# Batch 15's second tile scaled on ScalarE head by head, and 128-column idle products in the first scan's waits

## The diff under test

DVE no longer multiplies the second tile of the last batch by its reciprocal deviations (128 x 512 in one instruction). ACT does it in its slot of batch 15, right after it has made these deviations, in eight instructions of 128 x 64, each with its own scale per row. And in the three waits of the first scan PE's idle products are 128 columns wide instead of 512: 76, 16 and 16 instructions (9,728, 2,048 and 2,048 columns) instead of 6, 4 and 4 (3,072, 2,048 and 2,048 columns).

```diff
@@ -612,6 +612,11 @@
 
                 for _ in range(columns // 512):
                     mm(bank, ident_bf[:, :], ident_bf[:, :].unsqueeze(1).broadcast_to([P, 4, P]), start=True, stop=True)
+
+            def keep_clock_narrow(columns, bank):
+
+                for _ in range(columns // P):
+                    mm(bank[:, 0:P], ident_bf[:, :], ident_bf[:, :], start=True, stop=True)
 
             def scan_rows(b):
                 pe.wait_ge(*gates_kept.of(b + (GROUP - 1)))
@@ -830,14 +835,14 @@
             gates(Batch(GROUP - 1))
             scan_rows(ZERO)
             pe.wait_ge(dve_set, N_IDENT_SET)
-            keep_clock(3072, turn_ps)
+            keep_clock_narrow(9728, turn_ps)
             for i in range(2):
                 turn_round(Batch(GROUP), i)
-            keep_clock(2048, turn_ps)
+            keep_clock_narrow(2048, turn_ps)
             scan_turn(ZERO)
             for i in range(2):
                 turn_round(Batch(GROUP + 1), i)
-            keep_clock(2048, turn_ps)
+            keep_clock_narrow(2048, turn_ps)
             gates(Batch(GROUP))
             gates(Batch(GROUP + 1))
             slots_by_range(pe, slot)
@@ -986,6 +991,14 @@
                     act.wait_ge(*h_normed[0].of(b - 1))
                     act.wait_ge(*h_normed[1].of(b - 1))
                 af(h_r[:, :], h_log[:, :], ACT.Exp, scale=-0.5).then_inc(h_rstd.sem, 1)
+
+            def last_head_norm(b, t):
+                act.wait_ge(*h_rstd.of(b))
+                act.wait_ge(*h_centred[t].of(b))
+                for h in range(NH):
+                    cols = slice(h * DH, (h + 1) * DH)
+                    done = af(x1_at(b, t)[:, cols], x1_at(b, t)[:, cols], ACT.Copy, scale=h_r[:, t * NH + h:t * NH + h + 1])
+                done.then_inc(h_normed[t].sem, 1)
 
             def m_logs(b):
                 act.wait_ge(*m_moments.of(b))
@@ -1063,6 +1076,8 @@
                     keep_facs(m + 2)
                 if live(m):
                     head_rstd(m)
+                if m.k == B - 1:
+                    last_head_norm(m, 1)
                 if live(m - 1) and live(m):
                     m_logs(m - 1)
                 if live(m - 1) and live(m):
@@ -1388,7 +1403,6 @@
                 for t in range(T):
                     mix_stats(second, t)
                 mix_moments(second)
-                head_norm(dve, ve, last, 1)
                 mix_scale(second)
                 scale_heads(dve, ve, last, 1)
                 residual(dve, ve, last, 1)
```

## What the kernel has to compute

```python
def reference(x, ctx, igate_w, igate_b, fgate_w, fgate_b, out_w, kernel, s_in, s_k, bias):
    q = layernorm(x); k = v = ctx
    gi = concat([q, k, v], -1)
    ig, fg = gi @ igate_w.T + igate_b, gi @ fgate_w.T + fgate_b      # per head
    cs = cumsum(log_sigmoid(fg))                                     # the "scan"
    log_D = where(tril, cs[:, None] - cs[None, :], -inf) + ig[None, :]
    top = max(log_D, -1)
    C = (q @ k.T / sqrt(64)) * exp(log_D - top)                      # per head
    h = C / (max(abs(C.sum(-1)), exp(-top)) + 1e-6) @ v
    hn = (h - mean(h)) / sqrt(var(h) + 1e-5) * out_w                 # norm of each head
    x = x + hn
    z = fp8(layernorm(x).astype(bf16) / s_in)
    return x + ((z @ fp8(kernel / s_k)) * s_in * s_k).astype(bf16) + bias
```

## Where the time went without the edit

| | before |
|---|---|
| time, median of 3 runs | 276.07 us (274.13 to 276.36) |
| the profiled execution | 272.74 us |
| its span on the slowest core (core 6) | 271.0 us (cores: 264.4 to 271.0) |
| mean granted TensorE clock, core 6 | 0.958 of full |
| busy: PE, DVE, ACT, POOL | 214.9, 213.5, 169.8, 189.6 us |
| chain that ended last | PE 59%, DVE 11%, issue 10%, ACT 8%, DMA 7% |

### Profiler output for the unedited kernel

The page is one execution under the profiler, slowest core; times in us unless marked ns, Lnnn a source line. Parts: engine busy times, 40 slices in busy tenths (PEclk is TensorE's granted clock), DMA queues, the critical chain, the costliest instruction groups (busy, mean ns, idle before and its releaser), DMA issues.

```text
span 271.0 us, 10179 instructions; the slowest of 8 cores (264.4 to 271.0 us)
## 1 busy us (share of the span) xinstructions
PE 214.9 (79%) x3980; PEld 142.8 (53%) x3980; DVE 213.5 (79%) x542; ACT 169.8 (63%) x401; POOL 189.6 (70%) x170
## 2 busy tenths in 40 slices
PE   0269254599777989989788998897899999987692
PEld 0255032347556757656556675674656766654240
DVE  3546587756678799987987797798998989999972
ACT  2495563656573979778877875765666557545250
POOL 1995079797548776865786497489879788779700
PEclk9999959689997999999999999999999999999898
DMA  6979998975483575986585866636476446234015
GB/s 184 299 237 341 267 291 266 254 237 171 128 249 117 139 268 184 250 276 204 180 256 170 255 195 205 195 107 200 125 256 170 168 135 204 83 106 129 0 39 204
DMA packets 19179, 52.48 MB, mean 194 GB/s; under 512 B 3832, under 2 KB 6008, under 8 KB 19128
## 3 DMA queue, kind: packets, MB, share of 16 engines
q1 hardware_dynamic: 18608, 51.50, 61.4%
q10 hardware_dynamic: 520, 0.28, 0.5%
HBM read 41.72 MB, written 10.06 MB: 191 GB/s over the span
## 4 chain that ended last, share of the span: by engine, by line
PE 59%; DVE 11%; issue 10%; ACT 8%; DMA 7%; SPq 1%; ACTq 1%; POOL 1%; DVEq 0%; POOLq 0%
PE work L707 11%; PE y L763 7%; PE qk L673 7%; PE turn L614 4%; PE turn L606 4%; PE turn L591 4%; DMA x_sb<-in_x 4%; DMA query_parts<-parts 3%; PE work L686 3%; PE arg L653 3%; PE y L761 2%; PE work L720 2%; ACT zq L1022 2%; PE y L737 2%; PE y L614 2%
## 5 line engine op out<-in xcount | busy, mean ns | idle before, releaser
L400 POOL TENSOR_TENSOR x<-x,h_r 128x512 f32<-128x512 f32 x30 | 32.4, 1079 | 21.6 <-DVE x L1286 16.6
L407 POOL TENSOR_TENSOR x<-x,w_out 128x512 f32<-128x512 f32 x30 | 41.4, 1381 | 2.5 <-POOL x L400 0.5
L707 PE MATMUL work<-c_first,dec 128*64 128x65 f32 x512 | 36.3, 224 | 5.0 <-issue 3.4
L707 PEld LDWEIGHTS work<-c_first,dec 128*64 128x64 f32 x512 | 32.3, 138 | 13.3 <-issue 13.3
L868 ACT ACTIVATE dec<-arg 128x384 f32<-128x384 f32 x64 | 30.6, 478 | 10.1 <-PE arg L656 9.9
L412 POOL TENSOR_TENSOR x<-x,o_sb 128x512 f32<-128x512 f32 x29 | 36.7, 1285 | 0.0
L673 PE MATMUL qk<-qT,kT 64*64 64x128 f32 (+1 forms) x1024 | 30.8, 257 | 7.5 <-issue 4.2
L707 PE MATMUL work<-c_sb,dec 128*64 128x65 f32 x512 | 36.4, 224 | 0.0
L673 PEld LDWEIGHTS qk<-qT,kT 64*64 64x64 f32 x1024 | 25.9, 138 | 14.4 <-issue 11.6
L1236 DVE TENSOR_TENSOR dec<-qk,dec 128x768 f32<-128x768 f32 x32 | 30.3, 946 | 4.0 <-PE qk L673 3.8
L707 PEld LDWEIGHTS work<-c_sb,dec 128*64 128x64 f32 x512 | 32.2, 138 | 0.7 <-issue 0.7
(11 more groups left out here) (178 smaller groups left out, 550.2 us busy)
## 6 DMA issues: line engine op xcount, KB each, us to landing
c_sb<-in_ctx SPq DMA_DIRECT2D x16, 520.0 KB, 6.3
x_sb<-in_x SPq DMA_DIRECT2D x16, 512.0 KB, 6.6
kT<-in_keys SPq DMA_DIRECT2D x16, 512.0 KB, 9.0
o_sb<-in_x SPq DMA_DIRECT2D x16, 512.0 KB, 4.7
out<-o_sb SPq DMA_DIRECT2D x15, 512.0 KB, 3.5
c_first<-in_ctx SPq DMA_DIRECT2D x32, 130.0 KB, 4.8
arg_queries<-query_parts SPq DMA_DIRECT2D x15, 144.0 KB
query_parts<-arg_queries SPq DMA_DIRECT2D x2, 576.0 KB
```

Source lines behind the costliest of these rows:

```text
L400: eng.tensor_tensor(h, h, h_r[:, t * NH:(t + 1) * NH].unsqueeze(2).broadcast_to([P, NH, DH]), ALU.mult).then_inc(h_normed[t].sem, 1)
L407: eng.tensor_tensor(h, h, w_out[:, :], ALU.mult).then_inc(h_scaled[t].sem, 1)
L707: last = mm(work_ps[rows, u, c * W:(c + 1) * W], heads_dec[:, slot * Q:(slot + 1) * Q], src, start=True, stop=True)
```

## Expected

The prediction took the transfer to bound the first wait and PE, then ACT's order, the end. Both parts summed to 0 us, perhaps 0.3 us either way, giving 275.6 us, between 273.6 and 277.6 us.

## Timing with the edit

The edit cost 1.5% of the run time.

| | before | after |
|---|---|---|
| time, median | 275.06 us (20 runs) | 278.21 us (20 runs) |
| ratio, 95% interval | | 1.0146 (1.0108 to 1.0184) |
| profiled execution | 272.74 us | 275.83 us |
| its slowest span | 271.0 us (core 6) | 272.9 us (core 7) |
| time less slowest span | 1.74 us | 2.93 us |

The changed kernel is slower by 1.46% by the ratio, which leaves out the slow runs of either kernel (one die at a lower granted clock, or over 1.5% above the fastest run), and by 1.15% by the medians of all runs. The last line of the table matters: of the 3.1 us between the two profiled executions only 1.9 us lie inside the span. The difference between time and span is steady for one kernel, but not the same for both: over their runs it is 1.75 us before and 3.1 us after.

The account below looks back on a forecast made before the run.

Parts of the forecast that it names:

- The first wait is ruled by the transfer, and the narrow products fit into it.: First wait: the store (8.36 us) holds ACT until 46.28 us; 76 products, 4.7 us, fit PE's 7.59 us idle time.
- The hope that PE might keep the higher clock for the next turn: After the first wait: PE may stay at the higher clock for the turn at 36.51 us; worth 0 us on the path.
- ACT has room for the eight scalings.: At the end: eight scalings, at most 0.37 us each, 2.9 us, fit ACT's 3.37 us idle before 253.93 us.
- DVE's gain ends in a longer wait, as PE and ACT's order rule the end.: At the end: DVE loses a 1.25 us instruction, but PE's twelve idle products (4.45 us) and ACT's rounding rule the path.
- So the sum is 0 us, with 0.3 us either way.: Whole kernel: first wait 0 us on the path and no gain at the end, perhaps 0.3 us either way.
- The strongest way to a slower kernel: added instructions and another pattern put PE at its lower clock after the load, 279 us.: Stage after the load, first scores on the chain: TensorE at lower clock, 279 us; chance of slower by over 1%: 0.10.

## Afterwards

### Why the prediction was wrong

**The main cause.** The kernel became slower, by 1.46% (1.15% by the medians of all runs, 275.06 and 278.21 us), because the change altered the lengths of two engines' instruction streams, not because of the work that it moved. With all of that work kept, and only the lengths put back (34 more idle products on PE, so that its stream was 256 instructions or one whole fetch longer than before instead of 188, and two semaphore increments on DVE), the ratio was 1.0041 (0.9999 to 1.0082) and no longer 1.0146 (1.0108 to 1.0184).

**PE's part, inside the span: about 1%, what is left of the 1.46% when the 0.5% behind the span are taken off.** PE's instructions come in packets of 16,384 bytes, 256 instructions. Where one comes late PE stops in the middle of a straight run: for 2.02 us after 30 of 32 score products, while loads held the DMA engines for 96.9% of the time, and the granted clock over the 4 us behind it was 0.59. In the traces of the two kernels 61 of 62 such stops of over 0.4 us, behind the first 60 us, end 1.2 to 1.6 us after such a packet has landed. The 94 added products are 188 instructions, and move these edges to other work: the stops moved from before's products 710, 1335 and 1460 to 744, 1244 and 1494, and stood there too in a kernel with 188 semaphore increments on PE and no added product. The narrow products alone gave 1.0179 (1.0074 to 1.0284, four runs); with 34 more of them, a shift of one whole fetch, 1.0016 (0.9983 to 1.0050), with the stops back at the old places.

One rival of this is argued against and not excluded by a run of its own: that the 34 products gained by filling the wait and not by their number, as 13 more wide products there gained 0.7%. But the transfer released ACT at 46.1 us on the mean core with 76 narrow products and at 46.6 us with 110, and the first decay of the first batch (ACT's first exponential for it) started at 54.7 us in both.

**The tail's part, 1.35 us or 0.5%, behind the span.** The time stands 1.75 us above the slowest core's span before, and 3.1 us in the changed kernel. On each of the eight cores one instruction transfer of 8,192 bytes begins over 1 us behind the span's end before, and two after. With nine semaphore increments alone added on ACT, as many instructions as the scalings and their wait, it was 2.02 us and one transfer; with the scalings on ACT and DVE's stream restored to its length by two increments 2.03 us and one transfer. So DVE's two removed instructions bring 1.1 us, and ACT's nine 0.3 us.

The prediction's steps, one by one:

- *The first wait is ruled by the transfer, and the narrow products fit into it.* Right: they took 4.42 us, where 4.7 us were forecast, and left 4.65 us idle. The hope that PE might keep the higher clock for the next turn did not come true: 1.11 us before and after, at a granted clock of 0.50 both times.
- *ACT has room for the eight scalings.* Right: 2.02 us, under the 2.9 us set as a bound; ACT still waited 1.21 us before its next logarithm.
- *DVE's gain ends in a longer wait, as PE and ACT's order rule the end.* Right: the stretch from batch 14's moments to the last result went from 12.2 to 12.0 us on the mean core.
- *So the sum is 0 us, with 0.3 us either way.* This step failed. It priced instructions by the time on their engines alone, and took one that fits into idle time as free. Left out were the fetches of the streams: about 1% on PE, 1.35 us at the end. The range, up to 277.6 us, was too narrow for that.
- *The strongest way to a slower kernel: added instructions and another pattern put PE at its lower clock after the load, 279 us.* Near in time by luck: it names the added instructions, but the path is another. Filling the first wait with the same 9,728 columns in wide products, 26 instructions more, gave 0.9927 (0.9887 to 0.9966). The idle products' time and the clock behind them are not the loss.

What stays open: why the moved stops cost more than the old ones, and where. Summed over PE between the first decays of batch 1 and the end of batch 14 they are about as long (4.8 us on the mean core before, 4.9 us after), and one profile of each kernel does not settle how much each place, and the clock behind it, adds. On the mean core the stretch from batch 2 to 3 became shorter (13.5 to 11.9 us), that from 4 to 5 longer (11.1 to 13.0 us), that from 5 to 6 too (13.4 to 14.4 us). But with the narrow products alone these three take 39.9 us, and 39.9 us too with the 34 more that took the loss away (38.0 us before), so they do not show the cost; the second of these profiles was of the slowest of twelve runs, the first of the fastest of four. Nor is it shown why the wide filling gains 0.7%.

### What to carry to other kernels

Where a kernel streams thousands of instructions, a local change of their number moves every later instruction fetch; before a change of half a per cent or so is judged by its work, measure it once more with the stream padded to the old place within the fetch. Where "issue" stands in the middle of a straight run of products, look for a packet of the engine's instructions that lands just before the engine goes on, and at whether loads fill the DMA engines at that time; and compare the time with the span: what lies behind the span's end is in no row of the chain.

### What the hardware showed that was not expected

- Edges of PE's instruction packets are seen as stops: of 2.02 us in the case shown, 2.4 us on core 4 of the changed kernel, at the same products on up to eight of eight cores. PE goes on 1.2 to 1.6 us after the packet has landed (61 of 62 stops in the two kernels).
- The Trainium skill ("Runtime: NRT & Kernel Launch", section "Instruction fetch mechanics") gives blocks of 16 KiB. PE's packets agree (16,384 bytes); the packets on the other instruction queue are 8,192 bytes here, and the measurement decides.
- Removing two instructions from DVE's stream cost 1.1 us, behind the span's end, as a second packet of 8,192 bytes was fetched there.
- A semaphore increment on PE, with no product around it, took 0.14 us (188 in 27 us): it is no cheap filler. A 128-column product with its weight load took 58 ns, at a granted clock of 1.00.
